# Expert blocks of falling width, taken in the order of their row counts, and results scaled by ScalarE

## The diff under test

Blocks now have a width each, fixed when the kernel is built: experts 0 and 1 keep 320 rows and come first; the other fourteen are sorted by row count, the largest first, and get 320, 320, 312, 304 and so on in steps of 8, and never less than 256. VectorE sorts them (`order_experts`: each expert's key is compared with all others), and the engines read the number of the expert for each turn from a table. All operations that ran over 320 columns run over the block's width, and blocks of 256 rows have two pieces in place of three. `find_extras` gets the room of each expert's block from the same order. The scaling by gate weights moves from VectorE to ScalarE (an activation with a scale per partition), from chunk 0 to chunk 2 of the second block after. The loops over blocks are written out. GpSimd makes some constants for the sort during the attention stage.

```diff
         last_picks(NT - 1)
         last_slots(NT - 1)
         experts.split_up_low(dve, 1)
+        dve.wait_ge(last_step, routed(NT - 1, SLOTS))
...
-    QS = [(q * P, min(P, B - q * P)) for q in range(-(-B // P))]
-    Q = len(QS)
-    WHOLE = B // P
-    MOST = -(-N // B) - 1
-    EXTRAS = N * TOPK // B
+    FIXED = 2
+    SORTED = E - FIXED
+    LEAST, STEP = 2 * P, 8
+    widths = [B] * FIXED + [max(LEAST, min(B, B + STEP - STEP * s)) for s in range(SORTED)]
+    Q = -(-B // P)
+    MOST = -(-(N - LEAST) // B)
+    EXTRAS = N * TOPK // (LEAST + 1)
     PIECES = 2
-    assert B <= BANK and E % 2 == 0 and Q == WHOLE + 1
+    assert B <= BANK and E % 2 == 0 and all(LEAST <= w <= B for w in widths)
+
+    def width(s):
+
+        return widths[s] if s < E else B
+
+    def pieces(s):
+
+        return [(at, min(P, width(s) - at)) for at in range(0, width(s), P)]
+
+    def pieces_to(s):
+
+        return sum(len(pieces(i)) for i in range(s))
+
+    def puts_to(q, s):
+
+        return 16 * sum(1 for i in range(s) if q < len(pieces(i)))
+
+    def loads_to(s):
+
+        return 16 * sum(1 + (width(i) % P > 0) for i in range(s % 2, s + 1, 2))
...
-    def blocks(eng, block):
-
-
-        block(0, 0)
-        block(1, 1)
-        with eng.Fori(1, E // 2) as j:
-            block(2 * j, 0)
-            block(2 * j + 1, 1)
-
-    def early(s, d):
-
-        return isinstance(s, int) and s < d
...
+    def expert_of_block(eng, s):
+
+        if s < FIXED:
+            return s
+        return eng.value_load(turn_i[0:1, s - FIXED:s - FIXED + 1], min_val=FIXED, max_val=E - 1)
...
         sp.wait_ge(pv_done, 2 * NT)
         sp.wait_ge(scattered, 16 * TOPK * NT)
-        load_rows(0, 0)
-        load_rows(region, 1)
-
-        def ahead_two(s, i):
-
+        load_rows(0, 0, 0)
+        load_rows(1, region, 1)
+        sp.wait_ge(turns_ready, 1)
+
+        for s in range(E - 2):
+            e = expert_of_block(sp, s + 2)
             sp.wait_ge(w1_lo, DC * s + DC)
             sp.sem_inc(sp_waited, 1)
-            load_up(sp, s + 2, i)
+            load_up(sp, e, s % 2)
             sp.wait_ge(xt_done, DC * s + DC)
             sp.sem_inc(sp_waited, 1)
             sp.wait_ge(meta_done, s + 1)
             sp.sem_inc(sp_waited, 1)
-            load_rows(region * s + 2 * region, i)
+            load_rows(s + 2, e * region, s % 2)
             sp.wait_ge(w2_lo, PIECES * s + PIECES)
             sp.sem_inc(sp_waited, 1)
-            load_down(sp, s + 2, i)
-
-        with sp.Fori(0, E // 2 - 1) as j:
-            for i in range(2):
-                ahead_two(2 * j + i, i)
+            load_down(sp, e, s % 2)
...
         def x_high(s, i):
+            n = columns(s)
             for k in range(DC):
                 act.wait_ge(xt_done, DC * s + k + 1)
                 wait(act, h_done, HC * s - HC)
-                nc.scalar.copy(xT_hi[:, i, k, :], xt_ps[k][:, 0:B]).then_inc(x_hi, 1)
+                nc.scalar.copy(xT_hi[:, i, k, 0:n], xt_ps[k][:, 0:n]).then_inc(x_hi, 1)
 
         def gelu(s, c, e):
 
             act.wait_ge(h_done, HC * s + c + 1)
             wait(act, h_lo, HC * s + c - 1)
-            nc.scalar.activation(hid[:, c % 2, :], h_ps[c % 2][:, 0:B], ACT.Gelu, bias=b1T[:, bass.ds(HC * e + c, 1)]
+            n = columns(s)
+            nc.scalar.activation(hid[:, c % 2, 0:n], h_ps[c % 2][:, 0:n], ACT.Gelu, bias=b1T[:, bass.ds(HC * e + c, 1)]
                                  ).then_inc(gelu_done, 1)
 
         def evict(s, i, e):
 
+            n = columns(s)
             act.wait_ge(d_done, HC * s + HC)
             for k in range(DC):
-                nc.scalar.activation(yT[:, i, k, :], yT_ps[k][:, 0:B], ACT.Identity, bias=b2T[:, bass.ds(DC * e + k, 1)]
+                nc.scalar.activation(yT[:, i, k, 0:n], yT_ps[k][:, 0:n], ACT.Identity, bias=b2T[:, bass.ds(DC * e + k, 1)]
                                      ).then_inc(yT_ev, 1)
+
+        def add_weighted(s, i, written):
+            parts = pieces(s if isinstance(s, int) else E)
+            for q, (_, rows) in enumerate(parts):
+                act.wait_ge(yb_done, written + len(parts))
+                act.wait_ge(meta_done, s + 1)
+                half = q // 2 * D
+                nc.scalar.activation(y_sb[0:rows, i, q, :], yb_ps[q % 2][0:rows, half:half + D], ACT.Copy,
+                                     scale=wts[0:rows, i, q:q + 1]).then_inc(y_val, 1)
 
...
+        act.wait_ge(turns_ready, 1)
+        experts = {}
+        for s in range(E):
+            experts[s] = expert_of_block(act, s)
+            if s >= 2:
+                evict(s - 2, s % 2, experts.pop(s - 2))
             for c in range(HC):
-                gelu(s, c, s)
+                gelu(s, c, experts[s])
+                if c == 2 and s >= 2:
+                    add_weighted(s - 2, s % 2, pieces_to(s - 2))
                 if c < 2:
-                    down_high(s, i, c, j)
-                if c in (3, 5) and not last:
-                    up_high(act, s + 1, 1 - i, c // 2 - 1, nxt)
-                if c == 4 and not last:
-                    x_high(s + 1, 1 - i)
-
-        block_(0, 0, 0, 0)
-        block_(1, 1, 0, 1)
-        with act.Fori(1, E // 2 - 1) as j:
-            block_(2 * j, 0, j, j)
-            block_(2 * j + 1, 1, j, j + 1)
-        block_(E - 2, 0, E // 2 - 1, E // 2 - 1)
-        block_(E - 1, 1, E // 2 - 1, 0, last=True)
-        evict(E - 2, 0, E - 2)
-        evict(E - 1, 1, E - 1)
+                    down_high(s, s % 2, c, s // 2)
+                if c in (3, 5) and s < E - 1:
+                    up_high(act, s + 1, 1 - s % 2, c // 2 - 1, (s + 1) // 2)
+                if c == 4 and s < E - 1:
+                    x_high(s + 1, 1 - s % 2)
+        evict(E - 2, 0, experts[E - 2])
+        add_weighted(E - 2, 0, pieces_to(E - 2))
+        evict(E - 1, 1, experts[E - 1])
+        add_weighted(E - 1, 1, pieces_to(E - 1))
...
+        def order_experts():
+
+            dve.wait_ge(order_consts, 2)
+            square = [1, SORTED, SORTED]
+            do(nc.vector.scalar_tensor_tensor(out=key[:, :], in0=ahead[0:1, FIXED:E], scalar=float(E), in1=key_off[:, :],
+                                              op0=ALU.mult, op1=ALU.add))
+            do(tt(larger[:, :, :], key[:, :].unsqueeze(1).to_broadcast(square), key[:, :].unsqueeze(2).to_broadcast(square), ALU.is_gt))
+            do(red(out=place[:, :], in_=larger[:, :, :], axis=AX.X, op=ALU.add))
+            do(tt(chosen[:, :, :], place[:, :].unsqueeze(1).to_broadcast(square), turn[:, :].unsqueeze(2).to_broadcast(square),
+                  ALU.is_equal))
+            do(tt(chosen[:, :, :], chosen[:, :, :], number[:, :].unsqueeze(1).to_broadcast(square), ALU.mult))
+            do(red(out=turn_fp[:, :], in_=chosen[:, :, :], axis=AX.X, op=ALU.add))
+            nc.vector.tensor_copy(turn_i[:, :], turn_fp[:, :]).then_inc(turns_ready, 1)
+
         def find_extras():
 
 
             dve.wait_ge(const_ready, 1)
+            do(tt(chosen[:, :, :], place[:, :].unsqueeze(2).to_broadcast([1, SORTED, SORTED]),
+                  turn[:, :].unsqueeze(1).to_broadcast([1, SORTED, SORTED]), ALU.is_equal))
+            do(tt(chosen[:, :, :], chosen[:, :, :], room_of[:, :].unsqueeze(1).to_broadcast([1, SORTED, SORTED]), ALU.mult))
+            nc.vector.memset(room[:, 0:FIXED], float(B))
+            do(red(out=room[:, FIXED:E], in_=chosen[:, :, :], axis=AX.X, op=ALU.add))
+            nc.vector.memset(room_step[:, E - 1:E], 0.0)
+            do(tt(room_step[:, 0:E - 1], room[:, 1:E], room[:, 0:E - 1], ALU.subtract))
+            do(tt(starts[:, :, :], starts[:, :, :], room[:, :].unsqueeze(2).to_broadcast([1, E, MOST]), ALU.add))
...
+            do(tt(ended_n[:, :, :], ended[:, :, :], room_step[:, :].unsqueeze(1).to_broadcast([1, EXTRAS, E]), ALU.mult))
+            do(red(out=room_fp[:, :], in_=ended_n[:, :, :], axis=AX.X, op=ALU.add))
+            do(tt(room_fp[:, :], room_fp[:, :], room[:, 0:1].to_broadcast([1, EXTRAS]), ALU.add))
...
-            do(ts(before_fp[:, :], before_fp[:, :], float(B), float(B), ALU.mult, ALU.add))
+            do(ts(before_fp[:, :], before_fp[:, :], float(B), None, ALU.mult))
+            do(tt(before_fp[:, :], before_fp[:, :], room_fp[:, :], ALU.add))
...
         def split_hidden(s, i, c):
             dve.wait_ge(gelu_done, HC * s + c + 1)
             wait(dve, d_done, HC * s - 2 * HC + c + 1)
-            nc.vector.tensor_copy(out=hT_hi[:, i, c, :], in_=hid[:, c % 2, :]).then_inc(h_hi, 1)
+            n = columns(s)
+            nc.vector.tensor_copy(out=hT_hi[:, i, c, 0:n], in_=hid[:, c % 2, 0:n]).then_inc(h_hi, 1)
             dve.wait_ge(h_hi, HC * s + c + 1)
-            tt(hT_lo[:, i, c, :], hid[:, c % 2, :], hT_hi[:, i, c, :].bitcast(F32), ALU.subtract).then_inc(h_lo, 1)
-
-        def add_weighted(s, i, j):
-            for q, (_, rows) in enumerate(QS):
-                dve.wait_ge(yb_done, Q * s + Q)
-                dve.wait_ge(meta_done, s + 1)
```

(247 more changed lines are left out.)

6 lines of the change are left out of this document (1 added, 5 removed).

## The program it belongs to

```python
x = x + gnn(layernorm(x), x2, v, adj)
xf = layernorm(x)
w, idx = top_k(xf @ Wg + bg, 2)          # w then through a softmax
for e in range(16):                      # W1[e] 256 x 1024, W2[e] 1024 x 256
    h = gelu(xf @ W1[e] + b1[e])
    out += combine[:, e:e+1] * (h @ W2[e] + b2[e])
x = x + out
```

## The kernel as it stood

| | before |
|---|---|
| median of the runs | 879.23 us |
| profiled execution, and its span | 878.83 us, 876.9 us |
| TensorE matmul busy | 820.5 us (94%) |
| VectorE busy | 695.3 us (79%) |
| ScalarE busy | 649.6 us (74%) |
| GpSimd busy | 300.1 us (34%) |
| mean granted TensorE clock | 0.972 |

### Its profile

One profiled execution on the slowest core, in us unless ns is written; L12 is line 12 of the kernel. 1 busy time (PEld: TensorE's weight loads), 2 busy tenths in 40 slices (PEclk: granted clock), 3 DMA queues, 4 the chain that ended last, 5 costly groups with the idle time before them and its releaser, 6 DMA issues. The chain is left out here.

```text
span 876.9 us, 25016 instructions
## 1 busy us (share of the span) xinstructions
PE 820.5 (94%) x8866; PEld 716.8 (82%) x8866; DVE 695.3 (79%) x1518; ACT 649.6 (74%) x1004; POOL 300.1 (34%) x681
## 2 busy tenths in 40 slices
PE   5799999999999999999999999856999999999992
PEld 4568888888888888888888888745999999999992
DVE  6888888888888888888888988647787887878860
ACT  5599989889989989989989989714566656556630
POOL 6121224434434434434434432330132422423333
PEclk9899999999999999999999999977999999999997
DMA  9911201202201202202202200443457657566312
GB/s 298 273 41 23 44 21 38 56 21 38 56 21 38 56 21 38 57 17 42 56 15 44 55 11 19 155 134 119 145 134 199 165 144 211 141 167 190 84 14 27
DMA packets 55847, 75.12 MB, mean 86 GB/s; under 512 B 5408, under 2 KB 48576, under 8 KB 55744
## 3 DMA queue, kind: packets, MB, share of 16 engines
q1 hardware_dynamic: 46016, 56.90, 20.8%
q0 software_dynamic: 9728, 16.86, 11.8%
HBM read 66.25 MB, written 16.92 MB: 95 GB/s over the span
## 5 line engine op out<-in xcount | busy, mean ns | idle before, releaser
L905 PE MATMUL ps<-ident,scores 128*128 128x128 f32 x2048 | 275.4, 278 | 3.3 <-DVE probsT L819 1.8
L905 PEld LDWEIGHTS ps<-ident,scores 128*128 128x128 f32 x2048 | 227.0, 141 | 54.3 <-ACT probsT L497 20.6
L471 ACT ACTIVATE scores<-scores,row_min 128x2048 f32<-128x2048 f32 x127 | 256.2, 2018 | 1.6 <-DVE row_min L704 1.6
L497 ACT COPY probsT<-ps 128x512 f32<-128x512 f32 x384 | 212.5, 588 | 59.4 <-PE ps L905 59.4
L704 DVE CUSTOM_DVE_ANT_0 scores<-ps,mask,row_min 128x1024 f32<-128x1024 f32 x128 | 164.4, 1284 | 31.2 <-DVE row_min L682 20.8
L682 DVE CUSTOM_DVE_ANT_0 scores<-ps,mask 128x1024 f32<-128x1024 f32 x128 | 156.5, 1223 | 35.5 <-PE ps L888 32.6
L888 PE MATMUL ps<-keysT,queriesT 96*128 96x512 f32 x512 | 155.5, 421 | 5.7 <-issue 2.4
L924 PE MATMUL ps<-probsT,values 128*32 128x128 f32 x4096 | 137.9, 276 | 0.8 <-DVE outT L826 0.8
L1291 POOL DMA_INDIRECT out<-y_sb,ids x48 | 73.7, 1536 | 167.6 <-DVE y_sb L1446 157.9
L1337 ACT ACTIVATE hid<-ps,b1T 128x320 f32<-128x320 f32 x128 | 67.6, 529 | 78.8 <-PE ps L1514 53.6
L924 PEld LDWEIGHTS ps<-probsT,values 128*32 128x32 f32 x4096 | 104.1, 109 | 21.8 <-issue 21.8
(11 more groups left out here) (201 smaller groups left out, 1083.1 us busy)
## 6 DMA issues: line engine op xcount, KB each, us to landing
w_raw<-in_L_ffn_W SPq DMA_DIRECT2D x32, 1024.0 KB, 7.3
mask<-in_adj POOLq DMA_DIRECT2D x16, 512.0 KB, 6.3
slots_x<-probsT SPq DMA_DIRECT2D x16, 260.0 KB, 6.9
x_in_sb<-slots_x SPq DMA_DIRECT2D x16, 260.0 KB, 2.7
scores<-in_L_gnn_x SPq DMA_DIRECT2D x4, 512.0 KB, 7.7
x_q<-in_x SPq DMA_DIRECT2D x16, 128.0 KB, 2.2
probsT<-in_x SPq DMA_DIRECT2D x1, 2048.0 KB, 14.6
values<-in_L_gnn_v SPq DMA_DIRECT2D x1, 2048.0 KB, 18.6
```

What stands on the lines that cost most here:

```text
L471: nc.scalar.activation(buf, buf, ACT.Exp, bias=row_min[:, 1, g % 4:g % 4 + 1], scale=-1.0, accum_out=row_sum[:, bass.ds(t * H + g, 1)]).th ...
L497: nc.scalar.copy(probsT[:, g, BPG * grp:BPG * grp + BPG, :], t_ps[grp % 2][:, :].rearrange("p (c n) -> p c n", n=P)).then_inc(act_ev, 1)
L905: last = nc.tensor.transpose(t_ps[grp % 2][:, i * P:i * P + P], scores[:, h % SM, m:m + P], ident[:, :])
```

## A guess before measuring

The prediction took TensorE to set the pace where the change acts. It summed 879.2 - 21.8 (columns) - 3.1 (third pieces) - 1.4 (tail) + 3.3 (table) + 1 (friction) = 857.2, predicting 857 us, range 851 to 867.

## Timing with the edit

Run time went down by 2.9%.

The changed kernel takes 853.52 us (median, 852.83 to 853.72); the one before took 879.39 us in the runs beside it. The ratio is 0.9705, interval 0.9689 to 0.9722: some 26 us less. The profiled span is 851.9 us (before 876.9), the mean granted clock 0.973.

A forecast was written before the change was run, and what follows sets the result against it.

The forecast's parts named there:

- Direction and main cause: Expert blocks: TensorE sets the pace, so fewer columns and pieces shorten them; faster given 0.92, same 0.02, slower 0.06.
- Columns: TensorE's expert blocks: 544 columns fewer over sixteen blocks, times 96 matmuls and 0.417 ns, 21.8 us less.
- The rival: Expert-block matmuls: a floor at some 134 ns each would halve the column gain, about 866 us; no chance given.
- Third piece: Five narrow blocks lose their third piece, four transposes each at some 155 ns: 3.1 us less.
- Friction: Narrower expert blocks: a little friction, 1 us more.
- Other engines: Blocks of width 256: VectorE needs some 10.5 us, ScalarE some 9.6, TensorE about 12.7, so neither takes over.
- Table and sort: Start of expert stage: longer table of extra blocks adds 3.3 us; sorting, about 2.5 us, hides in VectorE's wait.
- Tail: End of the kernel: one scatter issue fewer, 1.4 us less.
- Slower side: An expert overfills its narrower block; one unpipelined extra block at the end, some 30 us, gives about 888 us; slower 0.06.

## Review

### Why the prediction was right, and what it had too small

**Direction and main cause: right.** The prediction said that TensorE sets the pace of the expert blocks and that fewer columns shorten them. The kernel went from 879.39 to 853.52 us. With every block put back to 320 rows, and all the rest of the change kept, it took 881.28 us, 0.3% more than before: the widths carry the whole gain, and order, written-out loops and the move of the scaling together carry none. In the trace the steady blocks (from the first twelve down products at full clock to the last down product) take 205.77 us in place of 232.64.

**Columns: right.** 544 columns less, times 96 matmuls, times 1/2.4 ns, were put at 21.8 us. Twelve matmuls took 1.76 us at 320 columns and 1.44 us at 256, that is 147 and 120 ns: 26.7 ns for 64 columns, which is 0.417 ns each. The rival, a floor of some 134 ns under each matmul, fell. The Trainium skill ("TensorE: Matmul & The Clock Gate", section "Wait — 56ns, not 53.3ns?") gives N / 2.4 ns plus about 2.5 ns at the full clock. The trace agrees on the slope; the fixed part is 13.3 ns in this stream, in which each matmul also has a weight load of its own. What makes up the 13.3 ns was not tested.

**Third piece: mis-sized.** Four transposes less in five blocks were put at an average of 155 ns, 3.1 us. That average was the step that failed. Transposes of whole 128-row pieces take 110 ns (0.44 us for four); the dear part is the piece with fewer than 128 rows on its way in. With it the transposes of the rows took 1.00 us for six, 0.56 more, and the first six products behind them 1.08 instead of 0.88 us. With 0.22 us for its two transposes back a third piece costs 0.56 + 0.20 + 0.22 = 0.98 us a block. Five blocks without it, with the last transposes back in the tail, are 5 x 0.76 + 4 x 0.22 = 4.7 us. With no block narrower than 264, so a third piece of 8 rows in those five blocks, the kernel took 859.33 us, by the ratios 6.6 us more than changed. Its steady blocks took 5.54 us more: 1.6 of it is columns, 3.9 the third piece. In the kernel before the weight loader stands idle for 0.17 us ahead of each load of 64 partitions (the first line also holds the two full loads behind such a one):

```profile
733.50 0.41 PEld L1502 LDWEIGHTS ps<-ident,x_in_sb 64*128 64x128 f32 x3 [0.17 <-issue]
734.07 0.14 PEld L1502 LDWEIGHTS ps<-ident,x_in_sb 64*128 64x128 f32 x1 [0.17 <-issue]
```

The Trainium skill ("TensorEngine Tiling (Array Packing)", section "Key Properties") says that changing the tiling mode drains TensorE. The trace would fit it: the extra time stands at the switch to weights of 64 partitions and at the first product after it. That such weights are a change of mode here, and that a drain is the cause, was not tested.

**Friction: not there.** 1 us was added for narrower blocks running less smoothly. TensorE was busy 50.00 of 50 us between 750 and 800 us. Columns and pieces, 21.8 + 4.7 = 26.5 us, stand against 26.87 measured, and 0.4 is left over; the prediction had 21.8 + 3.1 - 1 = 23.9. That 3.0 us is most of the distance from the predicted 857 to 853.52 us.

**Other engines: right.** About 10.5 us of VectorE and 9.6 of ScalarE in a narrow block were forecast to stay under TensorE's 12.7. A block of 256 takes 12.38 us and holds 10.25 us of VectorE work and 9.46 of ScalarE. Even with the scaling back on VectorE (44.42 of 50 us from 750 to 800 us, against 40.53) the kernel took 853.61 us, the same.

**Table and sort: right.** The longer table was put at +3.3 us on the path; block 1 starts 3.08 us later after the first up product. Leaving the whole table out gave 843.49 us, 8.7 us less by the ratios, and block 1 started 8.0 us sooner after the first up product: the table's 7.9 us are paid in full. The sort ran while the last rows were under way, and VectorE then waited another 6.27 us for them:

```profile
583.70 0.15 DVE L1456 SCALAR_TENSOR_TENSOR key<-ahead,key_off 1x14 f32<-1x14 f32 x1
...
592.53 0.49 DVE L1512 TENSOR_TENSOR xT_lo<-ps,xT_hi 128x320 fp32r<-128x320 f32 x1 [6.27 <-ACT xT_hi L1375]
```

**Tail: right.** 1.4 us less was forecast, 1.30 came, with two scatters in place of three. **Slower side:** the extra block didn't come; all experts fitted. So no run shows what one costs, which was put at some 30 us.

**Not forecast, and small.** The first up product came 1.26 us later, and the restart of block 1 (from its first up product to the first twelve down products at full clock) was 1.17 us shorter. The latter varied from 15.20 to 16.54 us over six traces with the same work there. It goes with the granted clock, which stays at 0.50 (1.2 GHz) for over 5 us from the first product of block 1 in the kernel before and for about 3 us in the changed one. What sets the start (592.07 to 594.08 us over the same six) stays open; one of the experiments shares that part with the changed kernel word for word and began 2.0 us earlier, so it isn't to be put on the change.

### What to carry to other kernels

Where TensorE is busy without a gap, padding columns cost their full price (0.417 ns per column and matmul here, measured from 320 down to 256 columns), and ordering blocks by size so that widths can fall is a way to get at them; a size that ends in whole 128-row pieces gains more than its columns say. Moving work between two engines that both have slack changes the share columns and not the time. Bookkeeping on one partition in a pipeline's first block is paid in full when the next block waits behind it: here the table costs 8 us, a third of what the widths bring, and needs a place where TensorE doesn't wait for it; no run tried one.

### What was not expected of the hardware

A product of 264 columns doesn't always take the same time. In the kernel with no block under 264, twelve took 1.44 us in one block (120 ns, as at 256 columns) and 1.52 us in the next (127 ns), and this alternated with the two sets of buffers; at 320 and 256 columns both sets gave the same. Its cause wasn't looked into. A third piece of 8 rows costs nearly what one of 64 does: six transposes 0.89 against 1.00 us. And in the narrow blocks the weight loads fill 49.88 of 50 us (750 to 800 us), where they had 48.15 between 700 and 750 us in the kernel before; whether a column is still worth 0.417 ns below 256 no run shows.
